# A Strassen level in the second expert product, with keys and values moved to DRAM

**Trace summary.** How to read it: one execution, slowest core, us unless ns; L and a number is a source line. 1 busy time by engine, 2 the same in 40 slices (tenths; PEclk the granted TensorE clock), 3 DMA queues, 4 the chain that set the end, 5 groups by cost and what they waited for, 6 DMA issues and landing times.

```text
span 4479.8 us, 59801 instructions; the slowest of 8 cores (4457.8 to 4479.8 us)
## 1 busy us (share of the span) xinstructions
PE 4290.0 (96%) x20754; PEld 1825.0 (41%) x20754; DVE 1660.2 (37%) x2200; ACT 1586.9 (35%) x2053; POOL 447.5 (10%) x851
## 2 busy tenths in 40 slices
PE   6999999999999999999989999999999999999998
PEld 2444343444444444444434443344443444444443
DVE  4243534323434333323442434433325333323334
ACT  2223444333333433333312244443333433333332
POOL 1111010011010010011010101010010110011000
PEclk9999999999999999999999999999999999999999
DMA  7544343445544444444484434343355444444433
GB/s 147 97 85 64 57 71 62 64 69 80 130 90 78 67 73 65 67 69 69 85 155 83 85 60 69 62 69 66 60 84 129 69 71 67 66 69 73 67 65 94
DMA packets 146477, 352.70 MB, mean 79 GB/s; under 512 B 17416, under 2 KB 17544, under 8 KB 144656
## 3 DMA queue, kind: packets, MB, share of 16 engines
q0 software_dynamic: 121856, 297.92, 42.2%
q1 hardware_dynamic: 24336, 50.97, 3.7%
HBM read 629.90 MB, written 16.78 MB: 144 GB/s over the span
## 4 chain that ended last, share of the span: by engine, by line
PE 79%; issue 6%; DVE 5%; DMA 4%; ACT 4%; SPq 1%; DVEq 0%; ACTq 0%; POOLq 0%
PE pA L464 36%; PE pB L569 31%; DMA out<-xt 3%; PE pA L501 3%; PE pV L533 2%; PE pS L517 2%; ACT L657 2%; DVE acc L839 1%; PE pA L517 1%; DVE y L893 1%; ACT h L657 1%; PE pB L551 1%; DVE hl L846 1%; DMA obc<-ob 1%; PE pS L434 1%
## 5 line engine op out<-in xcount | busy, mean ns | idle before, releaser
L569 PE MATMUL pB<-W,h 128*128 128x512 bf16 x8192 | 1860.5, 380 | 14.3 <-DVE y L889 13.4
L464 PE MATMUL pA<-xn,W 128*128 128x512 bf16 x8192 | 1807.0, 379 | 49.6 <-ACT h L657 48.9
L893 DVE TENSOR_TENSOR y<-pB,y 128x512 f32<-128x512 f32 x960 | 657.7, 688 | 2277.8 <-PE pB L569 2277.4
L569 PEld LDWEIGHTS pB<-W,h 128*128 128x128 bf16 x8192 | 771.6, 98 | 1050.1 <-issue 185.7
L464 PEld LDWEIGHTS pA<-xn,W 128*128 128x128 bf16 x8192 | 779.5, 98 | 1004.7 <-issue 86.4
L657 ACT ACTIVATE h<-pA,b1s 128x512 bf16<-128x512 f32 x1024 | 697.2, 687 | 1177.2 <-PE pA L464 1176.5
L839 DVE TENSOR_TENSOR acc<-acc,X 128x1024 f32<-128x1024 f32 x384 | 468.6, 1220 | 19.9
L289 POOL DMA_DIRECT2D W<-w x512 | 270.2, 529 | 1627.9 <-PE pA L464 1609.2
L688 ACT ACTIVATE X<-pS 128x1024 bf16<-128x1024 f32 x256 | 261.7, 1022 | 450.7 <-PE pS L519 368.4
L295 POOL DMA_DIRECT2D W<-w x256 | 135.4, 535 | 2189.9 <-PE pB L569 2189.0
L688 ACT ACTIVATE X<-pA 128x1024 bf16<-128x1024 f32 x256 | 260.4, 1017 | 0.0
(11 more groups left out here) (110 smaller groups left out, 1587.2 us busy)
## 6 DMA issues: line engine op xcount, KB each, us to landing
W<-w POOLq DMA_DIRECT2D x512, 256.0 KB, 4.2
W<-w POOLq DMA_DIRECT2D x256, 512.0 KB, 7.3
xt<-x SPq DMA_DIRECT2D x64, 256.0 KB, 3.5
out<-xt SPq DMA_DIRECT2D x64, 256.0 KB, 3.8
xt<-x SPq DMA_DIRECT2D x24, 512.0 KB, 4.1
qws<-qw POOLq DMA_DIRECT2D x32, 256.0 KB, 4.4
ows<-ow POOLq DMA_DIRECT2D x7, 1024.0 KB, 10.9
y<-x SPq DMA_DIRECT2D x8, 512.0 KB, 13.7
```

Of the source, the lines that this page charges most:

```text
L464: mm = e.matmul(A[i % 2], W1[:, u, cc, :], xn[half][:, cc, ts * 512:(ts + 1) * 512], start=(cc == 0), stop=(cc == 7))
L569: mm = e.matmul(B[r % 2], h[:, u, t * 128:(t + 1) * 128], W2[:, dh, u, :], start=(u == 0), stop=(u == 7))
L893: e.tensor_tensor(out=y[:, dh, t, :], in0=B[RG[gc, i] % 2], in1=y[:, dh, t, :], op=ALU.add).then_inc(s_y, 1)
```

**Starting point.**

- median of 3 executions: 4487.22 us (4477.48 to 4548.97)
- the profiled execution: its span: 4479.8 us, the slowest of 8 cores (4457.8 to 4479.8)
- TensorE matmuls, busy: 4290.0 us, 96%
- VectorE: 1660.2 us, 37%
- ScalarE: 1586.9 us, 35%
- GpSimd: 447.5 us, 10%
- TensorE in the chain of waits that ended last: 79%
- mean granted TensorE clock of that core: 0.993

**Computes.**

```python
xn = layernorm(x)
# attention with keys and values from a convolution of stride 2
q  = xn @ q_w.T + q_b
xd = conv1d(xn, conv_w, stride=2, per channel) + conv_b
k, v = xd @ k_w.T + k_b, xd @ v_w.T + v_b
s  = softmax(q k^T / 8) v, 16 heads of 64;  s = s @ out_w.T + out_b
# all 8 experts, dense, weighted by one gate value per token
h  = gelu(einsum('nd,edh->neh', xn, w1) + b1)
y  = einsum('neh,ehd->ned', h, w2) + b2
g  = silu((y * norm_g).sum(over the experts))
out = x + s * g
# x [16, 2048, 1024], w1 [8, 1024, 2048], w2 [8, 2048, 1024]
```

**Modification.** The second product of a chunk is cut into halves of tokens, of hidden columns and of output columns, and made as seven products of halves in place of eight. Each is made in four groups of four matmuls, so a chunk has 28 groups and 112 matmuls, not 16 and 128. Some groups go on in a bank that an earlier product filled. VectorE adds each of the 28 to `y`. VectorE makes sums of the hidden halves in every chunk, and sums of the weights in the first pass, which are stored to DRAM and loaded in later passes.

All groups of both products and the query projections now share one ring of four banks. The scores have one tile of two banks; the denominators go through it. Keys and values are stored to DRAM and loaded for each pair of heads. GpSimd sums the exponents, except those of the second job in a chunk of two jobs, which VectorE sums. The layer norm's inverse roots, from the second group of tokens on, are made by Newton steps on GpSimd, and their transposes move into the first product's stage. Twelve, not eight, of a pass's 16 groups of the output projection come after its last chunk.

```diff
+SLOT1 = [1, 4, 7, 10, 13, 16, 19, 22]
+SLOT2 = [1, 2, 4, 5, 7, 8, 10, 11, 13, 14, 16, 17, 20, 22, 23, 25]
+LAST = {1: 25, 2: 27}
+DEN0 = 19
+VISIT = {0: {}, 1: {s: k for k, s in enumerate(SLOT1)}, 2: {s: k for k, s in enumerate(SLOT2)}}
+KVSLOT = {(28 * j) // 16: j for j in range(16)}
...
+ORDER = [(P1, 0), (P1, 1), (P2, 0), (P2, 1), (P6, 0), (P6, 1), (P7, 0), (P7, 1),
+         (P5, 0), (P5, 1), (P4, 0), (P4, 1), (P3, 0), (P3, 1)]
+OPENS = (P1, P2, P7)
+WSLOT = {P1: 0, P2: 1, P3: 2, P5: 3, P6: 4, P7: 5, P4: 6}
+DEST = {P1: (0, 0), P2: (0, 0), P6: (1, 0), P7: (1, 1), P5: (1, 1), P4: (1, 0), P3: (0, 1)}
+FIRST = (P1, P6, P7, P3)
+FREED = {P1: 16, P2: 18, P6: 20, P7: 22, P5: 24, P4: 26, P3: 28}
+TO = [0, 1, 4, 5, 2, 3, 6, 7]
+
+
+def position(n):
+    step, (prod, side) = n // 14, ORDER[n % 14]
+    return prod, 2 * step + side
...
+            user.append(("h", 16 * g + i + 1))
+        for n in range(JB[g], JB[g + 1]):
+            rq[n] = len(user)
+            user.append(("q", n + 1))
+        for n in range(28):
+            rp[g, n] = len(user)
+            user.append(("y", 28 * g + n + 1))
+    return rg, rq, rp, user
+
+
...
-        kf = sb("kf", [128, 8, 1024], BF16)
-        vp = sb("vp", [128, 8, 1024], BF16)
+        kvb = sb("kvb", [128, 4096], BF16)
-        W2 = sb("W2", [128, 2, 8, 512], BF16)
+        W2 = sb("W2", [128, 7, 4, 512], BF16)
+        hs = sb("hs", [128, 3, 4, 512], BF16)
...
-        pA = ps("pA", [128, 1024], F32)
-        pB0 = ps("pB0", [128, 512], F32)
+        pF = [ps(f"pF{i}", [128, 512], F32) for i in range(4)]
+        F = [t[:, :] for t in pF]
...
+        A11, A12 = h[:, 0:4, 0:512], h[:, 4:8, 0:512]
+        A21, A22 = h[:, 0:4, 512:1024], h[:, 4:8, 512:1024]
+        S1, S2, S4 = hs[:, 0, :, :], hs[:, 1, :, :], hs[:, 2, :, :]
+        LHS = {P1: A11, P2: A12, P3: S4, P4: A22, P5: S1, P6: S2, P7: A21}
...
+            def t_store(gc, j):
+                e.wait_ge(s_t, 4 * gc + [1, 3, 2, 4][j])
+                e.dma_start(out=w2s[gc, j].rearrange("p (a b) -> p a b", b=512),
+                            in_=Wb[3 + j]).then_inc(s_ts[j], 16)
+
+            def t_load(gc, prod):
+                j = WSLOT[prod] - 3
+                e.wait_ge(s_ts[j], 16 * NCHK)
+                e.wait_ge(s_l2, 28 * (gc - 1) + FREED[prod])
+                e.dma_start(out=Wb[3 + j], in_=w2s[gc % NCHK, j].rearrange("p (a b) -> p a b", b=512)
+                            ).then_inc(s_w2[3 + j], 16)
...
+                e.dma_start(out=kp[g % 2], in_=kD[p // 2, pr]).then_inc(s_kp[g % 2], 16)
+                e.dma_start(out=vpp[g % 2], in_=vD[p // 2, pr]).then_inc(s_vp[g % 2], 16)
...
+            def roots(T):
+                v = 15 * (T // 2 - 4) + 3
+                yy = rstd[:, :, 1:2]
+                for it in range(3):
+                    e.wait_ge(s_nr, v)
+                    e.tensor_tensor(out=nt[:, :, :], in0=vv[:, :, :], in1=yy, op=ALU.mult).then_inc(s_nr, 1)
+                    e.wait_ge(s_nr, v + 1)
+                    e.tensor_tensor(out=nt[:, :, :], in0=nt[:, :, :], in1=yy, op=ALU.mult).then_inc(s_nr, 1)
+                    e.wait_ge(s_nr, v + 2)
+                    e.tensor_scalar(out=nt[:, :, :], in0=nt[:, :, :], scalar1=-0.5, scalar2=1.5,
+                                    op0=ALU.mult, op1=ALU.add).then_inc(s_nr, 1)
+                    e.wait_ge(s_nr, v + 3)
+                    e.tensor_tensor(out=yy, in0=yy, in1=nt[:, :, :], op=ALU.mult).then_inc(s_nr, 1)
+                    v += 4
...
+            def sums(n, kc):
+                e.wait_ge(s_ex, 8 * n + kc + 1)
+                if kc == 1:
+                    if n > 0:
+                        e.wait_ge(s_sp, 2 * n)
+                    e.tensor_tensor(out=acc[:, :], in0=X[:, 0, :], in1=X[:, 1, :],
+                                    op=ALU.add).then_inc(s_sum, 1)
+                else:
+                    e.wait_ge(s_sum, 7 * n + kc - 1)
+                    e.tensor_tensor(out=acc[:, :], in0=acc[:, :], in1=X[:, kc % 2, :],
+                                    op=ALU.add).then_inc(s_sum, 1)
...
+                    if s - 1 in VISIT[nj]:
+                        k = VISIT[nj][s - 1]
+                        if k % 8 > 0 and k < 8:
+                            sums(JB[gc] + k // 8, k % 8)
...
+                    if gc in LNB and i in (4, 5, 9, 10):
...
+                        transposes(LNB[gc] + {4: 0, 5: 1, 9: 2, 10: 3}[i])
+                    if c == 0 and p > 0 and i < 12:
+                        o_group(p - 1, 4 + i)
...
+                def scores(k):
+                    n, kc = JB[gc] + k // 8, k % 8
+                    g = n // 2
+                    m = 8 * JB[gc] + k
+                    if k == 0:
+                        e.wait_ge(s_k, 16 * (b + 1))
+                        e.wait_ge(s_v, 16 * (b + 1))
+                        e.wait_ge(s_xe, [16, 24, 32, 32][p] if c > 2 else XT_NEED[p])
+                        e.wait_ge(s_fa, 16 * p)
+                        if c == 13:
+                            e.wait_ge(s_gv, 9 * p + 1)
+                        if pend:
+                            e.wait_ge(s_rb, 2 * JB[gc] - 1)
+                    if nj == 2 and k == 12:
+                        e.wait_ge(s_rb, 2 * JB[gc] + 1)
                     if kc == 0:
-                        e.wait_ge(s_q, JB[gc] + nj)
-                        e.wait_ge(s_k, 16 * (b + 1))
-                        e.wait_ge(s_h, 16 * gc + 16)
-                    for d in range(2):
-                        if bt > 0:
-                            e.wait_ge(s_ex, 2 * bt - 1 + d)
-                        ks = slice((kc + d) * 128, (kc + d + 1) * 128)
-                        e.matmul(SL[d][:, 0:512], kf[0:64, pr, ks],
-                                 q[0:64, n % 2, :], start=True, stop=True)
-                        e.matmul(SL[d][:, 512:1024], kf[64:128, pr, ks],
-                                 q[64:128, n % 2, :], start=True, stop=True).then_inc(s_sc, 1)
-
...
+                    e.wait_ge(s_ex, 8 * n + kc + 1)
...
+                def denominators(n, exps):
+                    e.wait_ge(s_sp, 2 * (n + 1))
+                    e.wait_ge(s_ex, exps)
+                    if c == 13:
+                        e.wait_ge(s_gv, 9 * p + 1)
...
+                        e.matmul(pS[0:64, 0:512], ones[:, 0:64], hl[:, d, 0:512],
                                  start=(d == 0), stop=(d == 1))
...
+                for s in range(28):
+                    prod, t = position(s)
+                    j = WSLOT[prod]
+                    if s == 0:
+                        e.wait_ge(s_h, 16 * gc + group_no(gc, 3, 0) + 1)
+                    if s == 2:
+                        e.wait_ge(s_h, 16 * gc + group_no(gc, 7, 0) + 1)
+                    if s in (4, 6, 8, 12):
+                        e.wait_ge(s_s, 12 * gc + {4: 11, 6: 10, 8: 10, 12: 12}[s])
+                    if s < 14 and s % 2 == 0:
+                        if j < 3:
+                            e.wait_ge(s_w2[j], 16 * (gc + 1))
+                        elif p == 0:
+                            e.wait_ge(s_t, 4 * gc + {3: 1, 5: 2, 4: 3, 6: 4}[j])
+                        else:
+                            e.wait_ge(s_w2[j], 16 * (gc - NCHK + 1))
+                    r = RP[gc, s]
                     ring_free(r)
+                    for k in range(4):
+                        mm = e.matmul(F[r % 4], LHS[prod][:, k, t * 128:(t + 1) * 128], W2[:, j, k, :],
+                                      start=(k == 0 and prod in OPENS),
+                                      stop=(k == 3),
+                                      skip_group_check=prod not in OPENS)
                     mm.then_inc(s_l2, 1)
+                    if pend and s == 0:
+                        denominators(JB[gc] - 1, 8 * JB[gc])
+                    if nj == 2 and s == DEN0:
+                        denominators(JB[gc], 8 * JB[gc] + 12)
+                    if s in VISIT[nj]:
+                        k = VISIT[nj][s]
+                        if k > 0:
+                            values(k - 1)
+                        scores(k)
+                    if nj and s == LAST[nj]:
+                        values(8 * nj - 1)
+                    if half == 0 and c in (2, 3) and s in KVSLOT:
+                        kv_group(b, c - 2, KVSLOT[s])
...
+                if pend:
+                    inverse(JB[gc] - 1)
...
+                for k in range(8 * nj):
+                    m = 8 * JB[gc] + k
+                    if k == 12:
+                        inverse(JB[gc])
+                    e.wait_ge(s_sc, m + 1)
+                    if m >= 2:
+                        n2, kc2 = (m - 2) // 8, (m - 2) % 8
+                        e.wait_ge(s_av, m - 1)
+                        e.wait_ge(s_sum, 7 * n2 + max(kc2, 1))
...
+            def ln_pair(T):
+                ln_stats(T)
+                ln_stats(T + 1)
...
+            def split(n):
+                e.wait_ge(s_sum, 7 * n + 7)
+                if n > 0:
```

(198 more changed lines are left out.)

615 lines of the change are left out of this document (281 added, 334 removed).

**Effect.** Slower: a run takes 0.75% more time than it did.

The changed kernel takes 4525.41 us in the median of ten runs (before 4485.43). By the six runs that are left, 4521 to 4527 us, the changed kernel is slower by a ratio of 1.0075, 95% interval 1.0047 to 1.0103. So it lies within 2%, but on the slow side, where 4375 us was forecast.

A forecast was written before the change was run, and what follows sets the result against it. The prediction took TensorE to bound every stage: some 255 us saved, about 140 us given back in new waits, so likeliest 4375 us against 4485.43 before, range 4290 to 4465 us.

The forecast's parts named there:

- 221 us for 1,024 matmuls: Second product: removing 1,024 of 8,192 matmuls at 0.216 us each saves 221 us, less about 15 us for 28 short groups.
- 48.9 us behind the Gelu: Start of chunks: TensorE's 48.9 us of waiting behind the Gelu should go, since four banks replace two.
- The evictions by VectorE: Second product: VectorE's evictions rise from 16 to 28 per chunk at 0.688 us, against 0.865 us of TensorE per group, and fit.
- The hidden sums: The 12 chunks without a job: hidden sums and the first evictions behind them cost perhaps 1 us each, 12 us.
- The strongest way to slower: GpSimd's sums pace the exponents: at 4.2 us against about 3.46 us available, 64 jobs lose some 330 us, time near 4700 us.
- The logarithm: In 48 chunks the first scores wait for a table load and logarithm in the shared tile: 1.2 us each, 58 us.
- two-job chunks at 40 us: Second half of 12 two-job chunks: seven sums of 1.22 us on top of evictions fill VectorE, costing 40 us.
- Layer norm: 30 us: Layer norm: roots made step by step on GpSimd, ahead of earlier transposes, may cost 30 us.

**Why the prediction was wrong.**

**The main cause.** The change takes the matmuls away that it should, and gives the time back in new waits of TensorE. In two-job chunks, where one tile of scores and one accumulator serve two jobs, they cost 71.7 us, shown by cutting the exponents and sums there. Behind a table load ahead of the first scores they cost 48.6 us in 38 one-job chunks, shown by putting a plain copy in the logarithm's place. In the layer norm's transposes they cost 23.5 us, shown by moving them, with more left. With all of these edits together the kernel ran at 4374 us, 148 us faster than the change and some 2.4% faster than the kernel before.

**What was right.** That TensorE bounds the kernel, and what leaves it: 221 us for 1,024 matmuls and 48.9 us behind the Gelu were to go. With the table load's wait taken away a one-job chunk falls from 64.17 to 60.7 us, 3.5 of the 4.2 us that these two terms make per chunk; the start of a chunk alone gave 0.70 us (30.05 to 29.35 us up to the second product). The evictions by VectorE fit as forecast: the second product waits 21 us in all for them, 14.3 of them once, at the start of the third pass, where the kernel before waits 10.5. The hidden sums, put down at 12 us, left no wait worth naming. The strongest way to slower, GpSimd's sums at 4.2 us, did not happen: they take 2.13 us, 1.75 times VectorE's 1.22 us. The Trainium skill, "GPSIMD Engine Reference", section "8. Key points", calls VectorE about twice as fast on elementwise work. The trace is near that.

**The logarithm: right in kind, a little small.** That the first scores would wait for the table load and the logarithm was put down at 58 us, 48 waits of 1.2 us; there were 48, and they sum to 71.5 us.

**The step that failed: two-job chunks at 40 us.** The sum looked only at VectorE's load in the second half of such a chunk, seven sums on top of the evictions, and put 40 us down for twelve chunks. Ten of them rose from 708.7 to 790.6 us, where the saving of 4.2 us each should have brought them to about 667: about 124 us, of which the logarithm's wait is 15; some 109 us are left, where ten twelfths of 40 are 33. What was left out is the loop through the one tile of scores: scores, exponent, values. The diff takes the second tile away, so TensorE visits the tile once for each block of 128 keys, and an exponent of 1.02 us was in the trace of before; at visits one group of 0.87 us apart it cannot be covered. TensorE waits about 0.41 us at six visits of a chunk, and 2.9 us where the second job takes over the accumulator. With the exponents alone cut to half their width such a chunk took 75.8 us on average in place of 79.1, and most of the short waits were gone; with the sums alone cut short it took 76.7 us and all seven waits stayed, the longest at 1.8 us; both together brought 72.7 us. Over the ten chunks that is 32, 23 and 63 us. With GpSimd making all sums it was slower, 80.6 against 78.8 us. So VectorE's load, which the forecast named, is not what holds these chunks up; VectorE has its part at the handover, where its split and first sum (1.23 and 1.22 us) stand in a row.

**Half clock: not foreseen.** Behind the wait of 2.9 us the next 3.80 us were granted 0.55 of the clock. Over the run TensorE was at 1.2 GHz for 206 us, 60 before; it was busy in 115 and 27 of them, so half of the 88 us more, about 44 us, is by estimate matmul time lost. It comes on top of the waits and goes with them: with exponents and sums cut, the two-job chunks of the third pass had no half clock at all, where the changed kernel has 20.5 us. The Trainium skill, "TensorE: Matmul & The Clock Gate", section "HAM oscillation — how this bites in real kernels", describes the same: waits inside a loop let the clock fall again and again, and the price is paid each time. The trace agrees, with 0.55 right behind the wait.

**Layer norm: 30 us was too little.** The forecast priced the roots made step by step on GpSimd, ahead of earlier transposes. In the six chunks that normalise tokens the transposes' wait rose from 29 to 80 us, and the chunks' time at half clock from 7 to 79 us. The roots are 4.3 us of a wait; in the longest, 16.0 us, the late load of `x` makes 6.6 us and VectorE's statistics 4.0. How much each makes over all six was not taken apart.

**Not in the sum at all.** Keys and values come from DRAM, and at two turns of a pass the first scores waited 8.6 and 13.4 us for them. And TensorE changes kind more often: between product, values and scores a matmul starts 0.31 to 0.34 us after the one before, not 0.216. Each visit has three such changes, some 0.3 us, and there are 512 visits where there were 256: by estimate some 80 us. Both were read from the trace and not tried.

The kernel with the three waits cut or moved is still nearly 160 us above the span of before less the two savings (4479.8 less 221 us and less 45 us, 0.70 us in each of 64 chunks). The changes of kind would be about half of it. The rest stays open; waits that are left are transposes (63 us), key loads (24 us) and values (37 us). Open too is whether a second tile of scores, or visits further apart, would win the 71.7 us back.

**What to carry to other kernels.**

When a saving shortens the work between two visits to a shared tile, or a buffer is given up to make room for it, price the turnaround of that tile: producer, the other engine's time, consumer, against what stands between the visits at their nearest. Count the visits as well: a tile half as large makes twice as many. Check the busiest stage apart from the average one; here one-job chunks won 2.3 us each and two-job chunks lost 8. And a wait of some microseconds on TensorE costs more than its length, since the matmuls behind it may run at half clock.

**What the runs showed of the hardware that was not expected.**

- The granted clock fell to half behind a wait of 2.9 us (0.55 over the 3.80 us that follow), and in the same chunk behind one of 1.47 us with one of 0.41 us soon after it (0.70 over 5.6 us). A one-job chunk with a single wait of 1.5 us kept 1.00.
- The table load for the logarithm starts only when the denominators are there, not while ScalarE idles (0.66 us before the load shown): the first scores waited 1.5 us in 48 chunks. With a copy in the logarithm's place the load comes one instruction later, and they waited 0.2 us.
- Matmuls of the product start 0.216 us apart; at each change between product, values and scores it was 0.31 to 0.34 us.
